# Cross-attention stages with the scores issued two steps ahead, the query projection moved to the odd steps, and the row sums put first on VectorE

## What was changed

On TensorE, `scores(g + 2)` stands where `scores(g + 1)` stood, and `scores(1)` comes before the loop. The query projection of a sequence moves from the end of the even step to the end of the odd step, and that of sequence 1 in front of the loop; its wait on the shared bank changes accordingly. ScalarE's copies of the queries and VectorE's preparation of the scores follow. On VectorE `sum_rows(g)` comes before the preparation and the normalising. No buffer is added, and no instruction.

```diff
@@ -480,8 +480,12 @@
                     pe.wait_ge(norm.normed.sem, norm.normed.at(n // 2 + 1))
                     if n == 0:
                         pe.wait_ge(kv_moved.sem, kv_moved.at(EARLY))
-                    if n >= 2:
-                        pe.wait_ge(spread_moved.sem, spread_moved.at(n - 1))
+                    elif n <= 2:
+                        pe.wait_ge(q_moved.sem, q_moved.at(n))
+                    elif project:
+                        pe.wait_ge(added.sem, added.at(n - 2))
+                    else:
+                        pe.wait_ge(spread_moved.sem, spread_moved.at(n - 2))
                     for m in range(QB):
                         for k in range(KT):
                             mm = nc.tensor.matmul(ps[:, P_BANK, m * S:(m + 1) * S], wq[:, k, m * P:(m + 1) * P],
@@ -529,7 +533,7 @@
                     pe.wait_ge(widened.sem, widened.at(n + 1))
                     if n >= 1 and project:
                         pe.wait_ge(added.sem, added.at(n))
-                    pe.wait_ge(q_moved.sem, q_moved.at(min(n + 2, B)))
+                    pe.wait_ge(q_moved.sem, q_moved.at(min(n + 3, B)))
                     for m in range(KT):
                         for t in range(TB):
                             mm = nc.tensor.transpose(ps[:, P_BANK, m * S + t * P:m * S + (t + 1) * P],
@@ -568,11 +572,13 @@
                                                   start=(k == 0), stop=(k == KT - 1))
                     mm.then_inc(bias_done.sem, 1)
                     pe.wait_ge(bias_ready.sem, bias_ready.at(1))
+                queries(1)
                 pe.wait_ge(kv_moved.sem, kv_moved.at(KV_UNITS))
+                scores(1)
                 for g in range(NG):
                     n, blk = heads(g)
-                    if g + 1 < NG:
-                        scores(g + 1)
+                    if g + 2 < NG:
+                        scores(g + 2)
                     transposes(g, 0)
                     if g >= 1:
                         values(2 * g - 1)
@@ -581,8 +587,8 @@
                     if blk == 1 and n >= 1 and project:
                         output(n - 1)
                     transposes(g, 1)
-                    if blk == 0 and n + 1 < B:
-                        queries(n + 1)
+                    if blk == 1 and n + 2 < B:
+                        queries(n + 2)
                     values(2 * g)
                 values(2 * NG - 1)
                 spread_sums(B - 1)
@@ -661,6 +667,7 @@
                 exponentiate(0)
                 for u in range(KV_UNITS - 2, KV_UNITS):
                     move_kv(u)
+                move_queries(1)
                 for g in range(NG):
                     n, blk = heads(g)
                     turn(2 * g)
@@ -669,8 +676,8 @@
                     if g + 1 < NG:
                         exponentiate(g + 1)
                     turn(2 * g + 1)
-                    if blk == 0 and n + 1 < B:
-                        move_queries(n + 1)
+                    if blk == 1 and n + 2 < B:
+                        move_queries(n + 2)
                 move_spread(B - 1)
 
             @block.vector
@@ -754,15 +761,16 @@
                     else:
                         nc.vector.tensor_copy(bias[:], bv[:]).then_inc(bias_ready.sem, 1)
                     dve.wait_ge(bias_ready.sem, bias_ready.at(1))
+                prepare_scores(1)
                 for g in range(NG):
                     n, blk = heads(g)
                     if blk == 0 and n >= 1:
                         widen_sums(n - 1)
-                    if g + 1 < NG:
-                        prepare_scores(g + 1)
+                    sum_rows(g)
+                    if g + 2 < NG:
+                        prepare_scores(g + 2)
                     if blk == 0 and n >= 1:
                         normalise(n - 1)
-                    sum_rows(g)
                     if blk == 1 and n >= 1:
                         add_output(n - 1)
                 widen_sums(B - 1)
```

## What the kernel has to compute

```python
# layer 1; layer 0 is the same without the mask
Q = split_heads(Query @ W_q.T)
K = split_heads(Key @ W_k.T)
V = split_heads(Value @ W_v.T)
scores = jnp.einsum('bhqd,bhkd->bhqk', Q, K) / jnp.sqrt(D_K)
scores = jnp.where(mask == 0, NEG, scores)
attn = jax.nn.softmax(scores, axis=-1)
X = jnp.einsum('bhqk,bhkd->bhqd', attn, V)
return merge_heads(X) @ W_o.T
...
x = x + xattn(layernorm(x), ctx_1024, ...)
```

## Where the time went without the edit

| what | number |
|---|---|
| median of 3 runs | 2565.96 us (2564.45 to 2572.04) |
| profiled execution | 2561.58 us, span 2559.7 us |
| TensorE busy | 2221.1 us, 87% of the span |
| VectorE busy | 1297.4 us, 51% |
| ScalarE busy | 1002.3 us, 39% |
| GpSimd busy | 509.5 us, 20% |

### Its profile

The page is one execution under the profiler, slowest core; times in us unless marked ns, Lnnn a source line. Parts: engine busy times, 40 slices in busy tenths (PEclk is TensorE's granted clock), DMA queues, the critical chain, the costliest instruction groups (busy, mean ns, idle before and its releaser), DMA issues. The chain is left out here.

```text
span 2559.7 us, 45479 instructions
## 1 busy us (share of the span) xinstructions
PE 2221.1 (87%) x18648; PEld 1634.6 (64%) x18648; DVE 1297.4 (51%) x1719; ACT 1002.3 (39%) x1745; POOL 509.5 (20%) x356
## 2 busy tenths in 40 slices
PE   5899979989887889977887599997899898799994
PEld 3566656667565653333465499996666665599993
DVE  3555536866685752238777522223677586411115
ACT  2566645620353544531155111111556564233331
POOL 1322311020222220001100122221444200222221
PEclk7899999999897989998998699998899998799996
DMA  6999970010100010005102466664100003455543
GB/s 202 318 325 327 328 214 18 1 34 1 26 2 20 1 46 5 1 0 122 45 1 82 153 218 227 224 216 147 47 2 2 18 1 139 145 182 179 181 148 103
DMA packets 209065, 284.84 MB, mean 111 GB/s; under 512 B 18496, under 2 KB 190160, under 8 KB 197216
## 3 DMA queue, kind: packets, MB, share of 16 engines
q1 hardware_dynamic: 201376, 261.48, 31.8%
q0 software_dynamic: 7488, 20.46, 2.3%
HBM read 201.56 MB, written 71.17 MB: 107 GB/s over the span
## 5 line engine op out<-in xcount | busy, mean ns | idle before, releaser
L2435 PE MATMUL psum<-L_ffn_tile_in,L_ffn_first 128*128 128x128 f32 x2964 | 347.7, 277 | 0.0
L2435 PEld LDWEIGHTS psum<-L_ffn_tile_in,L_ffn_first 128*128 128x128 f32 x2964 | 341.5, 194 | 0.1
L2473 PE MATMUL psum<-L_ffn_second,L_ffn_places 128*128 x1092 | 248.8, 379 | 1.2 <-DVE L_ffn_tile_out L2769 0.7
L2473 PEld LDWEIGHTS psum<-L_ffn_second,L_ffn_places 128*128 128x128 f32 x1092 | 201.5, 190 | 26.2 <-issue 2.0
L634 ACT COPY L_xattn_probsT<-psum 77x512 f32<-77x512 f32 x256 | 136.0, 578 | 79.8 <-PE psum L513 79.8
L2394 POOL DMA_INDIRECT L_ffn_out_rows<-L_ffn_tile_out,L_ffn_put_at x78 | 77.2, 990 | 438.5 <-ACT L_ffn_tile_out L2589 229.0
L2582 ACT ACTIVATE L_ffn_places<-psum,L_ffn_first 128x128 f32<-128x128 f32 x312 | 89.2, 369 | 190.0 <-PE psum L2435 190.0
L513 PE MATMUL psum<-identity,L_xattn_probs 128*77 128x128 f32 x1024 | 144.2, 286 | 21.9 <-ACT L_xattn_probsT L634 21.9
L513 PEld LDWEIGHTS psum<-identity,L_xattn_probs 128*77 128x77 f32 x1024 | 120.6, 154 | 42.0 <-ACT L_xattn_probs L627 26.0
L2769 DVE TENSOR_SCALAR L_ffn_tile_out<-psum,L_ffn_slot 128x256 f32<-128x256 f32 x39 | 18.9, 484 | 248.6 <-PE psum L2473 248.6
L1278 POOL TENSOR_TENSOR L_attn_scores<-L_attn_scores,L_attn_max 128x1024 f32<-128x1024 f32 (+1 forms) x32 | 87.8, 2752 | 233.4 <-DVE L_attn_max L1543 233.4
(11 more groups left out here) (437 smaller groups left out, 4443.5 us busy)
## 6 DMA issues: line engine op xcount, KB each, us to landing
L_ffn_first<-in_L_ffn_first SPq DMA_DIRECT2D x39, 1408.0 KB, 6.2
L_ffn_first<-in_L_ffn_first SPq DMA_DIRECT2D x39, 1028.0 KB, 4.9
rel_scores<-L_attn_by_distance SPq DMA_DIRECT2D x16, 1024.0 KB, 9.5
L_attn_scores<-rel_scores SPq DMA_DIRECT2D x16, 1024.0 KB, 7.7
rel_probs<-L_attn_probs SPq DMA_DIRECT2D x16, 1024.0 KB, 8.4
L_attn_probs_by_distance<-rel_probs SPq DMA_DIRECT2D x16, 1024.0 KB, 7.6
L_attn_lagged<-L_attn_projected SPq DMA_DIRECT2D x64, 140.0 KB, 3.2
rel_scores<-L_attn_by_distance SPq DMA_DIRECT2D x16, 512.0 KB, 8.7
```

Of the source, the lines that this page charges most:

```text
L2435: mm = nc.tensor.matmul(ps[:, bank, o:o + P], first[:, i % W1_BUFS, src[k]:src[k] + P], xT[:, i % 2, k, :], start=(k == 0), stop=(k == KT ...
L2473: mm = nc.tensor.matmul(ps[:, Y_BANK, 0:D], h[:, i % 2, m, :], second[:, bass.ds(e * (MT * D) + m * D, D)], start=(m == 0), stop=(m == MT ...
```

## Timing with the edit

The kernel now needs 0.64% less time.

The changed kernel takes 2551.01 us (median of 4 runs, 2547.08 to 2551.73); the kernel before, run again beside it, 2568.72 us (2564.45 to 2572.04). The ratio is 0.9936, with a 95% interval from 0.9917 to 0.9956: 16 us less, between 11 and 21. The profiled execution has a span of 2545.2 us, against 2559.7 us before.

The account below looks back on a forecast made before the run. TensorE was taken to bound layer 0 and nearly layer 3, with the scores-to-transposes chain dearest in layer 1. Terms -20 - 6 + 4 + 5 = -17 us, 2 given back: -15, so 2551 us, 8 in 10 between 2538 and 2563.

Parts of the forecast that it names:

- Layer 1, forecast 20 us less: Masked cross-attention: without the chain from scores to transposes it nears layer 0's time, 126 to about 106 us.
- a term for clock: Whole sum: 2 us given back for a lower clock after the new gaps, -17 becoming -15 us.
- Layer 2, forecast 6 us less: Cross-attention without output projection: the chain is the smaller part; 6 us off its 21 us idle.
- the shorter wait for the queries: TensorE, before scores: queries still copied just ahead of the scores needing them, so the wait stays, only shorter; no size.
- The gap in the even steps: TensorE: without query matmuls, the next values wait 0.65 us for VectorE's normalising, 7 times a stage, 4.5 us.
- The start: In front of the loop: scores(2) waits for step 1's maximum and subtraction, two of 1.44 us; 3 us a stage.
- Layers 0 and 3: Cross-attentions bound or nearly bound by TensorE: new waits against 2 to 4 us saved; about 4 and 5 us lost.
- The rival: Layers 0, 2, 3 fall to clock 0.89, layer 1 gains half: 2595 us at worst; slower overall given 0.10.

## Afterwards

### Why the prediction was right

The main cause, stated outright: the masked cross-attention of layer 1 was held up by a chain from the scores to the exponential, for which it left about one step: scores 0.81 us, masked copy 1.54, row maxima 1.44, GpSimd's subtraction 2.25 and the exponential 1.23 make 7.27 us without any handover. Its exponentials came 7.7 us apart in the mean (815.3 to 930.8 us, 15 steps), from the third on in turn 9.0 to 10.4 us and 5.7 to 6.4 us apart. Before 12 of the 16 ScalarE sat idle until GpSimd had subtracted, 33.0 us in all. With scores issued two steps ahead the chain has a further step; that idle time fell to 3.4 us, the exponentials came 6.6 us apart in the mean (815.3 to 914.1 us), and the stage fell from 137.0 to 118.8 us. The runs put the gain there: with the new order in that stage alone the kernel took 2537.7 us, a ratio of 0.9918 (0.9888 to 0.9948) to the kernel before, at least what the whole change brings (0.9936, 0.9917 to 0.9956); with the new order in the other three stages alone the ratio was 1.0018 (0.9993 to 1.0044), and the masked stage kept its chain (35.9 us of ScalarE's idle time before exponentials). The change as a whole is a gain in one stage, a smaller one in layer 2, and a loss in the two that TensorE already filled.

- **Layer 1, forecast 20 us less.** It was 18.2. The forecast took the stage down to near the time of layer 0, which has the same matmuls and no GpSimd in its chain; it came to 118.8 against 113.6 us. But it named the chain alone, and by the busy times that was less than half of it: TensorE's time without work fell from 20.9 to 13.4 us (137.0 - 116.1, 118.8 - 105.4), and its busy time from 116.1 to 105.4 us for the same matmuls, at a granted clock of 0.97 instead of 0.89. The second part is not all the change's: in one execution with the old order in this stage the clock was 0.96 and the stage took 132.3 us. At about equal clock the new order is therefore worth 13.5 us here (132.3 - 118.8), of which 12.3 us are time without work (25.7 against 13.4 us). The two traces put 18 us on it, of which about 5 go with the clock that the old order was granted. The forecast had a term for clock only in the other direction, and no new waits in this stage, where 7.5 us came in for the normalising and 1.7 us at the start; so its 20 us were right as a net length, and partly by luck. The Trainium skill says in "TensorE: Matmul & The Clock Gate", Part 1, that the array clock is either 1.2 or 2.4 GHz and that activity is what releases the higher one. By that, 0.89 is a share of time at each level. The trace agrees: one 128 x 128 transpose of this stage takes 272 ns at best and 496 ns at worst. In the kernel before a group of 8 took 1.80 us after a gap of 1.58 us, and another 1.07 us after a gap of 1.59 us, so one such gap does not settle the clock. Why the old order was granted 0.89 in one execution and 0.96 in another stays open.
- **Layer 2, forecast 6 us less.** It was 6.6, and the same 6.6 when layer 1 kept the old order. The waits behind the transposed probabilities fell from 7.3 to 0.4 us and those for the copied queries from 8.8 to 2.2 us; 4.8 us for the normalising and 3.2 us at the start came in. The forecast took off 6 us for the chain and charged this stage neither of the two new waits, which it had itself priced at 4.5 and 3 us for every stage, nor the shorter wait for the queries. These nearly cancel, so the size of this term is partly luck.
- **The gap in the even steps, forecast 0.65 us, 7 times a stage, because the query matmuls no longer fill the time until the normalising.** It was 0.69 us, 7 times: 4.8, 4.8 and 4.7 us in layers 0, 2 and 3, and 7.5 in layer 1. The reason held in layers 0 and 3, and in part in layer 1. With the query matmuls put back into the even steps, scores still two ahead, the four stages were 18.6 us shorter than in the changed kernel and the kernel took 0.9871 of the time before (0.9825 to 0.9916). In layer 2 the waits for the normalising stayed even so (5.7 us); why is open.
- **The start, forecast 3 us a stage, until the scores of step 1 are subtracted.** TensorE waited 3.1 to 3.2 us for the first subtraction in the unmasked stages. In the masked one it waits only until the scores are copied out of PSUM, 1.7 us.
- **Layers 0 and 3, forecast 4 and 5 us more.** They were 3.0 and 6.7. The forecast said that the wait for the copied queries stays, only shorter: in layer 3 it fell from 4.8 to 2.2 us, and in layer 0 the 2.7 us no longer appear among TensorE's waits. In layer 3 TensorE's waits grew by 4.0 us, from 9.0 to 13.0, and its busy time by 2.7 us (102.6 to 105.3) for the same matmuls at 0.99 instead of 1.00 of the clock. In the three unmasked stages the busy time changed by -0.8, +0.8 and +2.7 us, together about the 2 us that the forecast gave back for the clock; layer 0 lost none.
- **The rival, a clock of 0.89 in the three unmasked stages.** It did not come: they ran at 0.98 to 1.00. Gaps of 0.7 us, and one of 3 us at the start, did not bring the clock down to that.

The terms add up to -18.2 - 6.6 + 3.0 + 6.7 = -15.1 us of stages, against -15 forecast and -16 (11 to 21 less) measured. Outside the four stages the two traces differ by 6.8 us more between layers 1 and 2 and 6.2 us less in the rest, which nearly cancel. That the median met the forecast to a hundredth of a microsecond is luck: the runs spread over 4.7 us. And one step was missing. The forecast gave no price to moving the row sums to the front. That part is needed: with the row sums behind the normalising again and all else as changed, the query matmuls waited 3.4, 3.9 and 4.3 us in layers 0, 1 and 3 for VectorE to empty the shared bank, the four stages together grew by 7.9 us in one trace of each (layer 1 itself did not grow), and the kernel took 0.9997 (0.9972 to 1.0022) of the time before, so that by the ratio more than half of the gain was gone, and perhaps all. The trace accounts for 7.9 of the 16 us; whether more went, and how, stays open. The sum came out right without this step because the change makes both moves together.

### What to carry to other kernels

Issuing work a step earlier pays where the wait at the end of a chain is seen, and costs where the engine was full: price it by stage, and ask of every block that moves what it had been hiding where it stood. Here the query matmuls covered the time until the normalising was done, and keeping them there while still issuing the scores two ahead gave about twice the gain (0.9871 against 0.9936; the four stages 33.7 us shorter than before, against 15.1). When two engines share one PSUM bank, the order of the list on the draining engine sets when the other may write, so a long operation placed ahead of the drain can hold up the writer, here by 0.7 to 0.9 us at a time, although the two have nothing to do with each other.

### What the runs showed of the hardware that was not expected

In the masked stage of the changed kernel GpSimd's subtraction overlaps with VectorE's widening of the reciprocals (L722) in six of eight sequences, in the kernel before in one, and the copies then take longer. Changed kernel, timeline of layer 1, once with GpSimd at work and once without:

```profile
829.55 2.25 POOL L456 TENSOR_TENSOR L_xattn_scores<-L_xattn_kept_scores,L_xattn_max 128x1232 f32<-128x1232 f32 x1 [2.03 <-DVE L_xattn_max L698]
829.76 2.38 DVE L722 COPY L_xattn_rsums_by_channel<-L_xattn_rsums 128x256 f32<-128x256 f32 x2
...
845.77 0.49 DVE L722 COPY L_xattn_rsums_by_channel<-L_xattn_rsums 128x256 f32<-128x256 f32 x2
```

The two copies take 0.49 us alone and 2.38 us here, until GpSimd's subtraction is over; in five later sequences 1.26 to 1.27 us. Over the stage they take 9.7 us, in the kernel before 4.4 us. The Trainium skill says in "SBUF — State Buffer", section "Summary: rules for kernel authors", that when VectorE is in a 2-port mode and GpSimd works at the same time, the second to issue blocks until the first is done. The trace agrees with the block: the copy begins 0.21 us after GpSimd and ends 0.34 us after it. Which mode the copy was in is not shown. What it costs is only indicated: with the row sums behind the normalising the copies of seven sequences took 0.49 to 0.50 us and one 0.91 us, and TensorE's waits for the normalising in this stage were 5.3 us, the longest 0.8, instead of 7.5 us, the longest 3.0. That kernel differs in more than the overlap, so the 2.2 us are not all shown to come from it.

The stretch between the cross-attentions of layers 1 and 2, the same code in every kernel here, took 339.1, 340.3 or 340.4 us in three executions, at 0.92 of the clock, and 345.6 to 345.9 us in three others at 0.89. It was 339.1 and 345.8 us behind the old order, and 340.3 to 345.9 us behind the new one. So a difference of some 6 us between two traces can come with the clock alone, and the stages have to be compared one by one before a reason is given. What makes an execution take one or the other stays open.
